# Probability products in two groups per unit, and the maximum's chain ahead of batch 0's projection work

## The diff under test

The products of unit u were issued in four groups of four, in step 7 of slot u + 1 and in steps 1, 3 and 5 of slot u + 2. Now they are issued in two pairs of groups, in steps 2 and 6 of slot u + 2. The copy of the products out of PSUM moves from step 5 to step 6 and the finish from step 6 to step 7. In the slots that project batch 0, VectorE now runs the maximum's chain before it adds the projection to x; the statistics of the norm move into steps 2 to 5 of the next slot, one tile a step, and the reciprocal of the root into step 2 of a slot. Root, norm, tokens, gates and low parts come one slot later.

```diff
-        PV_AT = {7: (1, 0), 1: (2, 1), 3: (2, 2), 5: (2, 3)}
-        PVS_AT, FIN_AT = 5, 6
+        PV_AT = {2: (2, (0, 1)), 6: (2, (2, 3))}
+        PVS_AT, FIN_AT = 6, 7
...
-                   H + 8: ("tokens", 0), H + 9: ("tokens", 1), H + 10: ("gates", 0)}
-        ROOT_AT, NORM_AT, LOW_AT = H + 6, H + 7, H + 11
+                   H + 9: ("tokens", 0), H + 10: ("tokens", 1), H + 11: ("gates", 0)}
+        ROOT_AT, NORM_AT, LOW_AT = H + 7, H + 8, H + 12
...  TensorE
-                        lag, g = PV_AT[t]
+                        lag, groups = PV_AT[t]
                         u = s - lag
                         if unit(u):
-                            pe.wait_ge(exp_done, 16 * u + 4 * g + 4)
+                            pe.wait_ge(exp_done, 16 * u + 4 * groups[-1] + 4)
...
+                            for g in groups:
+                                for j in range(4):
+                                    last = nc.tensor.matmul(pv[32 * j:32 * j + 32, :], vst[u % 2][:, 2 * g + j // 2, :],
+                                                            probs[:, 4 * g + j, :], start=g == 0, stop=g == 3)
+                                last.then_inc(pv_done, 1)
...  VectorE, in the loop over t
+                    if s - 1 in PROJ_AT and PROJ_AT[s - 1][0] == "project" and 2 <= t < 6:
+                        g = PROJ_AT[s - 1][1]
+                        i = 4 * g + t - 2
+                        v.wait_ge(p_read, g + 1)
+                        nc.vector.bn_stats(stats[:, i, :], keep["xb"][:, i, :]).then_inc(b0_stat, 1)
+                        if t == 5:
+                            v.wait_ge(b0_stat, 4 * g + 4)
+                            for i in range(4 * g, 4 * g + 4):
+                                last = nc.vector.bn_aggr(mv[:, i, :], stats[:, i, :])
+                            last.then_inc(b0_var, 1)
+                    if s == ROOT_AT + 1 and t == 2:
+                        v.wait_ge(b0_root, 1)
+                        nc.vector.reciprocal(rstd[:, 0:NT], rstd[:, 0:NT]).then_inc(b0_inv, 1)
...  VectorE, at the end of a slot: these stood ahead of the maximum's chain and now stand behind it
+                if s in PROJ_AT and PROJ_AT[s][0] == "project":
+                    g = PROJ_AT[s][1]
+                    v.wait_ge(p_done, p_before(s, ("context", "project")) + 1)
+                    v.wait_ge(xb0_done, 1)
+                    x = keep["xb"][:, 4 * g:4 * g + 4, :].rearrange("p t d -> p (t d)")
+                    nc.vector.tensor_tensor(x, misc[:], x, ALU.add).then_inc(p_read, 1)
+                if s in PROJ_AT and PROJ_AT[s][0] == "gates":
...
```

More of the change, by code:

```diff
@@ L834, in _ @@
                     if t in PV_AT:
-                        lag, g = PV_AT[t]
+                        lag, groups = PV_AT[t]
                         u = s - lag
                         if unit(u):
-                            pe.wait_ge(exp_done, 16 * u + 4 * g + 4)
-                            if g == 0:
+                            pe.wait_ge(exp_done, 16 * u + 4 * groups[-1] + 4)
+                            if groups[0] == 0:
                                 pe.wait_ge(v_set, u + 1)
-                            if g == 0 and u >= 1:
+                            if groups[0] == 0 and u >= 1:
                                 pe.wait_ge(pv_copied, u)
[L844 to L847, removed]
+                            for g in groups:
[3 more added lines that the diff above has]
+                                last.then_inc(pv_done, 1)
                     if t == FIN_AT and unit(s - 2):
@@ L1048, in _ @@
                             nc.vector.tensor_scalar(g, g, m_hat[:, i:i + 1], None, ALU.add).then_inc(sub_done, 1)
[L1049 to L1074, removed]
                 if unit(s):
@@ L1090, in _ @@
                     nc.vector.tensor_reduce(m_hat[:], mparts[:, 0:2, :].rearrange("p a t -> p t a"), AX_X, ALU.add).then_inc(m_hat_done, 1)
+                if s in PROJ_AT and PROJ_AT[s][0] == "project":
[5 more added lines that the diff above has]
+                if s in PROJ_AT and PROJ_AT[s][0] == "gates":
+                    v.wait_ge(p_done, len(PROJ_AT))
+                    nc.vector.tensor_tensor(keep["logit"][:, 0:NT, :], misc[:, 0:NT * NE].rearrange("p (t e) -> p t e", e=NE),
+                                            keep["bg"][:].unsqueeze(1).to_broadcast([P, NT, NE]), ALU.add)\
+                        .then_inc(p_read, 1)
 def ffn(nc, a, keep, out):
```

## The program it belongs to

```
scores = einsum('bhqd,bhkd->bhqk', Q, K) * scale
scores = scores + c2p + p2c                 # position terms, gathered by clip(j - i + 64, 0, 127)
probs  = softmax(scores, axis=-1)
ctx    = einsum('bhqk,bhkd->bhqd', probs, V)
x      = layernorm(x + ctx @ Wo.T + bo)     # batch 0's share of this runs inside the attention loop
```

## Baseline

| | |
|---|---|
| median of 3 runs | 790.54 us (787.89 to 790.74) |
| the profiled execution: its time, its span | 788.77 us, 787.0 us |
| TensorE matmul (PE) busy | 719.9 us, 91% |
| VectorE (DVE) busy | 578.6 us, 74% |
| ScalarE (ACT) busy | 512.3 us, 65% |
| GpSimd (POOL) busy | 409.6 us, 52% |
| probability products (L845) | 1024 matmul records, 605 ns each, 136.4 us busy |
| exponentials (L935) | 512, 278.5 us busy |

### Its profile

How to read it: one execution, slowest core, us unless ns; L and a number is a source line. 1 busy time by engine, 2 the same in 40 slices (tenths; PEclk the granted TensorE clock), 3 DMA queues, 4 the chain that set the end, 5 groups by cost and what they waited for, 6 DMA issues and landing times. The chain is left out here.

```text
span 787.0 us, 17691 instructions
## 1 busy us (share of the span) xinstructions
PE 719.9 (91%) x5702; PEld 493.2 (63%) x5702; DVE 578.6 (74%) x1576; ACT 512.3 (65%) x964; POOL 409.6 (52%) x691
## 2 busy tenths in 40 slices
PE   5428599999999999999998999999997999899995
PEld 4226366666666666666665666666643888788884
DVE  4844688888888888898888788788882664475554
ACT  4521367777777777777777777777676646364563
POOL 8446665776577756785566895677224203100004
PEclk9859899999999999999999999999999999999998
DMA  7568878877887778777777677777810200000001
GB/s 190 113 207 255 249 229 243 258 213 224 242 256 216 224 233 248 233 223 219 241 225 212 194 210 226 241 223 221 272 5 3 60 1 1 1 1 1 1 1 53
DMA packets 166473, 131.24 MB, mean 167 GB/s; under 512 B 13088, under 2 KB 156000, under 8 KB 166384
## 3 DMA queue, kind: packets, MB, share of 16 engines
q1 hardware_dynamic: 165488, 129.64, 56.3%
q0 software_dynamic: 320, 0.34, 0.3%
q10 hardware_dynamic: 576, 0.13, 0.1%
HBM read 88.99 MB, written 40.83 MB: 165 GB/s over the span
## 5 line engine op out<-in xcount | busy, mean ns | idle before, releaser
L935 ACT ACTIVATE probs<-tps 128x512 f32<-128x512 f32 x512 | 278.5, 597 | 117.9 <-PE tps L808 97.4
L1030 DVE TENSOR_REDUCE st<-nat 128x1 f32<-128x640 f32 (+1 forms) x256 | 218.2, 852 | 0.0
L1026 DVE CUSTOM_DVE_ANT_0 near<-nat,skew 128x384 f32<-128x384 f32 (+1 forms) x256 | 133.1, 520 | 83.4 <-PE nat L773 57.0
L725 POOL TENSOR_SCALAR fix<-cmask,raw 128x128 f32<-128x128 f32 x248 | 89.8, 384 | 154.6 <-ACT raw L957 154.6
L760 PE MATMUL nat<-kst,qst 126*128 126x192 bf16 (+7 forms) x1056 | 155.4, 270 | 10.4 <-DMA pskew<-skew_ring 7.6
L729 POOL TENSOR_TENSOR raw<-raw,fix 128x1024 f32<-128x1024 f32 x62 | 146.9, 2369 | 5.2
L801 PE MATMUL tps<-qst,kst 128*128 128x512 bf16 (+3 forms) x512 | 141.9, 306 | 3.6 <-ACT probs L935 2.6
L845 PE MATMUL pv<-probs,vst 128*32 128x512 f32 x1024 | 136.4, 605 | 0.8 <-ACT probs L935 0.8
L808 PE MATMUL tps<-ident,near 128*128 128x128 f32 x704 | 129.9, 274 | 0.0
L760 PEld LDWEIGHTS nat<-kst,qst 126*128 126x128 bf16 x1056 | 79.3, 97 | 61.7 <-DVE st L1026 29.6
L957 ACT ACTIVATE raw<-misc 128x512 f32<-128x512 f32 x122 | 73.2, 600 | 35.9 <-PE misc L880 30.4
(11 more groups left out here) (216 smaller groups left out, 969.2 us busy)
## 6 DMA issues: line engine op xcount, KB each, us to landing
skew_ring<-raw SPq DMA_DIRECT2D x64, 512.0 KB, 3.9
skew<-skew_ring SPq DMA_DIRECT2D x32, 1024.0 KB, 6.3
pskew<-skew_ring SPq DMA_DIRECT2D x64, 512.0 KB, 6.1
kst<-kparts SPq DMA_DIRECT2D x32, 96.0 KB
skew_ring<-zeros SPq DMA_DIRECT2D x1, 2048.0 KB
kst<-kparts SPq DMA_DIRECT2D x32, 64.0 KB
raw<-in_L_ffn_W SPq DMA_DIRECT2D x2, 1024.0 KB, 11.2
qparts<-probs SPq DMA_DIRECT2D x6, 256.0 KB, 3.3
```

The lines of the kernel that those rows point to most:

```text
L725: last = nc.gpsimd.tensor_scalar(fix[:, t, :], mask[:], r[:, kind, t, col:col + 1], 0.0, ALU.mult, ALU.add)
L935: nc.scalar.activation(probs[:, n, :], tps[n % 2][:], ACT.Exp, scale=SCALE).then_inc(exp_done, 1)
L1026: nc.vector.tensor_tensor_reduce(out=near[u % 2][:, t, x0:x1], in0=nat[t % 2][:, 0:hi - lo], in1=skew[u % 2][:, t, x0:x1], scale=1.0, scal ...
L1030: nc.vector.reduce_max(st[:, t, 1:2], nat[t % 2][:, hi - lo:T], AX_X).then_inc(far_done, 1)
```

## A guess before measuring

TensorE was taken to set the pace, its matmuls filling the 15.88 us steady slot. The 790.5 us before, plus 13 us (net 0.4 us a slot), minus 2.5 us for batch 0, gave about 801 us, range 776 to 810 us.

## Timing with the edit

The edit cost 5.1% of the run time.

The changed kernel took 831.99 us (median of 4 runs, 827.98 to 833.94) against 790.64 us for the kernel before (4 runs, 787.89 to 796.13): a ratio of 1.0507, with a 95% interval of 1.046 to 1.0553. It is slower by about 41 us, far outside the predicted range.

What follows compares the result with a forecast made beforehand.

Steps and rivals of the forecast that it cites:

- the merge: Steady slots: two product groups in a row save TensorE one entry and exit, twice a slot, 0.4 us a slot.
- -2.5 us for batch 0: Batch 0's projection stretch of 17.50 us loses its wait for the maximum, 1.2 us from each of two slots.
- ScalarE's wait: Between tiles 2 and 6, TensorE needs about 4.2 us, ScalarE 4.8 us; TensorE waits 0.6 to 0.8 us a slot.
- VectorE's term: At the slot's end, VectorE's chain now meets the finish in tile 7, costing 0.1 us more a slot.
- GpSimd's copy of V: It waits for the later product group, which eats into the slack of the skewed loads; no size given.

## Afterwards

### Why the prediction was wrong

The main cause of the 41 us is that the products' new places leave TensorE waiting 1.4 us in every slot of 16.85 us, while the merge saves only 0.4 us. That is 0.97 us a slot, about 29 of the 43.7 us between the two profiled runs. With the products, their copy and the finish moved and batch 0's work left as it was, the kernel took 833.71 us, as much as with the whole change. The forecast had the direction and this mechanism, but 13 us for it and -2.5 us for batch 0, so 801 us and at most 810.

The merge was said to save 0.4 us a slot. That held: a pair holds TensorE 1.85 us against 2.00 us for two groups, the products' busy time fell by 13.3 us, and in the kernel with both moves told below, slots with no wait of TensorE took 15.40 to 15.50 us against 15.88. The pairs' own length gives 0.3 us of it. The rest lies ahead of a group: its first product started 0.31 us behind a matmul of 512 columns (315.66 to 315.97 in the kernel before), where another matmul started 0.22 us behind such a one (302.14 to 302.36), and a slot now has two such entries and not four. A page of the Trainium skill, "TensorEngine Tiling (Array Packing)", section "Key Properties", says that changing the tiling mode drains the engine; the later start at a group's entry and the shorter pair agree with it.

ScalarE's wait in the four steps that were left without products was put at 0.6 to 0.8 us a slot. That held too: with two subtractions moved out of that stretch to the pairs, where ScalarE idles, the slot fell from 16.85 to 16.09 us.

The step that failed in the steady slots is VectorE's term: the wait for its chain at the slot's end, which the finish now joins, was put at "0.1 us more". It measured 0.5 to 0.6 us: with the first pair one step earlier, ahead of tile 2, the slot fell from 16.85 to 16.26 us. Over 32 units the missing 0.45 us is about 14 of the 31 us by which the forecast fell short. The forecast saw the finish join the chain, but not that tile 7 now stands behind 1.9 us of products. VectorE idles 2.26 us there, and then tile 7, finish, chain and tile 0 run one behind another ahead of tile 2, which shares a bank with tile 0. With both moves made at once, the subtractions and the first pair, the slot was still 15.83 us, since VectorE, idle 1.90 us beside the pair and busy 13.76, then set the pace. The two moves gave 0.76 and 0.59 us alone and 1.02 us together: removing TensorE's two waits uncovers another.

The second failed step is batch 0, where VectorE runs the maximum's chain ahead of the projection's sum: "-2.5 us". In the changed kernel the eleven slots that serve batch 0 took 16.8 us longer, of which about 10.7 are the steady loss and 6 are their own. The finish in step 7 now stands directly before the transposes and projections at the slot's end, which wait 0.57 us for its sum; the context and tokens slots rose from 0.5 to 1.2 us above a steady slot, and the project slots fell only from 1.9 to 1.7. The slot of the gates went from 1.8 to 4.1 us above, in part at half the clock. The first of the eleven lost 0.9 us more than before, as VectorE's two subtractions of step 0 took 3.33 us in it beside two GpSimd instructions, against 2.18 us. The reordering alone, with the products and the finish left in their old steps, measured a ratio of 0.9999 (0.9974 to 1.0024): its two project slots gained 0.9 us each, and the slot of the root (1.7 us longer, at a lower clock) and one tokens slot (1.0 us longer) gave it back.

Two stretches were not in the sum. From the last unit to the experts 2.7 us were added; it comes with the pairs, since this stretch took 26.4 us with the products alone moved and 22.6 us, as before, with the reordering alone. The experts, unchanged, took 184.9 us in the profiled run against 179.2. The larger part of that is one collision of VectorE with GpSimd, told below, for which TensorE waited 3.78 us. Of the seven profiled kernels the three with this collision took 184.9 to 186.1 us for the experts, and the four without it, the pairs alone among them, 179.1 to 180.7; so it is not the change's in any fixed amount.

GpSimd's copy of V, now waiting for the pair in step 6, was named as a risk to the skewed loads. In the steady slots of the changed kernel no wait of TensorE points to it; no run tests it by itself.

### What to carry to other kernels

Groups of work on the bottleneck engine that nobody needs at once are spacers: they give every other engine its time between two demands. Before gathering them, add up what each other engine must do in each stretch that loses its spacer, and what it can do during the gathered burst, with the number of buffers in mind; average busy shares (VectorE 74%, ScalarE 65% here) don't show it. And a small step moved to the last place of a loop body delays whatever was put behind that body.

### What the runs showed of the hardware

VectorE was held up by GpSimd. The two subtractions of step 0 took 0.68 us in the kernel before and 1.22 us after, when they fell on GpSimd's 2.4 us subtraction of 128 x 1024 (302.77 to 305.13 in one slot, whose subtractions began at 304.39). In the kernel before, GpSimd's had ended at 306.76 when VectorE's began at 307.37. In the experts of the changed kernel a product of 128 x 64, 0.30 us before, took 3.69 us while GpSimd worked; VectorE, then GpSimd, then TensorE's next matmul:

```profile
653.83 2.80 POOL L1205 TENSOR_SCALAR b2diag<-b2rep,tile_mask 64x128 f32<-64x128 f32 x8 [7.13 <-DMA b2rep<-in_L_ffn_b]
...
655.32 3.69 DVE L1501 TENSOR_TENSOR gw<-gate,rank 128x64 f32<-128x64 f32 x1
...
656.60 2.33 POOL L1211 TENSOR_TENSOR xb<-xb,bf 128x1024 f32<-128x1024 f32 x1
...
659.85 0.51 PE L1303 MATMUL pf<-x_hi,tab 128*128 128x512 f32 x1 [3.78 <-DVE hg L1546]
```

VectorE's product ends at 659.01, just behind GpSimd's second instruction, at 658.93. The Trainium skill's page "SBUF — State Buffer", section "Who interferes with whom", calls the port pair that the two share an exclusive lock; these rows agree with that. Here the product, begun at 655.32 beside a group of eight GpSimd instructions, stayed blocked through the next one too. Tenths of a us decided: in the four kernels without the collision the same product began 1.2 to 1.3 us after the first instruction of that group, not 1.5, and took 0.23 to 0.30 us. Why that is enough, these runs do not show.

TensorE's clock fell in some runs, and not in all, where light matmuls followed a wait. In the changed kernel's slot of the gates TensorE waited 0.57 us, then multiplied by 8 columns for 1.9 us, and the granted clock went from 2.4 to 1.2 GHz for some 3 us, by stretch:

```profile
551.00:552.00 1.00, 1.00 (x11) 0.93 (x11) 0.22 (x3) 0.00 (x0) 1.00 (x1) 1.00 0.00 0
552.00:553.00 1.00, 1.00 (x6) 0.75 (x5) 0.22 (x2) 0.00 (x0) 1.00 (x1) 0.57 0.00 0
553.00:554.00 1.00, 1.00 (x6) 0.79 (x5) 1.00 (x3) 0.37 (x1) 1.00 (x2) 0.50 0.00 0
```

Before, the same matmuls followed a group of products without a wait, and the clock stayed at 2.4 GHz. But in the two kernels with the first pair behind tile 1 the same wait of 0.57 us and the same matmuls left it at 2.4 GHz too, and the slot of the gates stood 2.2 to 2.5 us above a steady slot and not 4.1. So the wait and the light matmuls are not enough by themselves; what else it takes, these runs do not show.
